# Denominators and values of attention for two graphs at once, constant vectors on VectorE, the final norm on ScalarE and GpSimd, and a new order, in a four-layer graph network

**Profiler page.** The page is one execution under the profiler, slowest core; times in us unless marked ns, Lnnn a source line. Parts: engine busy times, 40 slices in busy tenths (PEclk is TensorE's granted clock), DMA queues, the critical chain, the costliest instruction groups (busy, mean ns, idle before and its releaser), DMA issues.

```text
span 148.2 us, 4235 instructions; the slowest of 8 cores (144.8 to 148.3 us)
## 1 busy us (share of the span) xinstructions
PE 135.0 (91%) x1632; PEld 126.4 (85%) x1632; DVE 110.1 (74%) x299; ACT 101.9 (69%) x340; POOL 60.3 (41%) x100
## 2 busy tenths in 40 slices
PE   5979999999999999999899999999999998949900
PEld 5969999899999999999899999999899997938800
DVE  4060054697679799998988779766889999997883
ACT  3337889979796497729696799987964973931310
POOL 1305139899980396517330806360029030030300
PEclk9986999999999999999999999999999999995985
DMA  2999983000000000000000000000000001002012
GB/s 70 192 287 301 322 249 76 4 2 7 0 4 0 4 0 0 2 4 0 4 0 0 2 4 0 0 0 4 4 0 2 4 0 75 0 0 73 4 57 85
DMA packets 4244, 6.84 MB, mean 46 GB/s; under 512 B 512, under 2 KB 3072, under 8 KB 4096
## 3 DMA queue, kind: packets, MB, share of 16 engines
q1 hardware_dynamic: 4080, 6.56, 15.3%
q10 hardware_dynamic: 144, 0.02, 0.1%
HBM read 5.52 MB, written 1.05 MB: 44 GB/s over the span
## 4 chain that ended last, share of the span: by engine, by line
PE 68%; DVE 25%; ACT 3%; issue 2%; POOL 0%; DVEq 0%; POOLq 0%
PE psum L702 56%; PE psum L705 12%; DVE pT L555 4%; DVE negmax L543 3%; DVE stats L605 2%; DVE row L638 2%; DVE row L630 2%; DVE row L626 1%; DVE inverseT L571 1%; DVE outT L573 1%; ACT w L473 1%; DVE rsquare L617 1%; DVE mv L608 1%; DVE rsquare L615 1%; DVE rstd L619 1%
## 5 line engine op out<-in xcount | busy, mean ns | idle before, releaser
L458 ACT ACTIVATE expS<-psum,negmax 128x128 f32<-128x128 f32 x128 | 36.1, 393 | 6.3 <-DVE negmax L543 6.3
L331 POOL TENSOR_TENSOR loT<-xT,hiT 128x256 fp32r<-128x256 f32 x24 | 17.7, 750 | 33.0 <-ACT hiT L410 32.8
L543 DVE TENSOR_REDUCE negmax<-psum 128x4 f32<-128x512 f32 x32 | 20.6, 683 | 9.9 <-PE psum L702 9.7
L555 DVE SCALAR_TENSOR_TENSOR pT<-adjT,psum 128x512 f32<-128x512 f32 x32 | 21.2, 682 | 5.7 <-PE psum L705 5.6
L705 PE MATMUL psum<-ident,expS 128*128 128x128 f32 x128 | 18.5, 277 | 0.0
L384 POOL TENSOR_TENSOR loT<-outT,hiT 128x256 fp32r<-128x256 f32 x8 | 5.8, 738 | 31.0 <-ACT hiT L499 31.0
L705 PEld LDWEIGHTS psum<-ident,expS 128*128 128x128 f32 x128 | 14.2, 140 | 1.3 <-issue 0.4
L702 PE MATMUL psum<-pT,v 128*32 128x128 f32 x256 | 11.0, 294 | 2.4 <-DVE pT L555 2.4
L410 ACT ACTIVATE hiT<-xT 128x256 fp32r<-128x256 f32 x24 | 9.6, 427 | 5.0 <-DMA xT<-xT_in 3.8
L702 PE MATMUL psum<-pT,picks 128*32 128x128 f32 x256 | 10.8, 291 | 0.0
L425 ACT ACTIVATE qT<-psum,columns 128x256 f32<-128x256 f32 x16 | 8.0, 499 | 3.9 <-PE psum L702 3.8
(11 more groups left out here) (176 smaller groups left out, 397.1 us busy)
## 6 DMA issues: line engine op xcount, KB each, us to landing
xT<-xT_in SPq DMA_DIRECT2D x4, 256.0 KB, 7.9
w<-w_in SPq DMA_DIRECT2D x2, 512.0 KB, 7.4
w<-w_in SPq DMA_DIRECT2D x1, 1024.0 KB, 10.7
w<-w_in SPq DMA_DIRECT2D x1, 769.0 KB, 9.3
out<-row SPq DMA_DIRECT2D x3, 256.0 KB, 2.5
adjT<-adjT_in SPq DMA_DIRECT2D x4, 128.0 KB, 7.8
adj<-adj_in SPq DMA_DIRECT2D x4, 128.0 KB, 7.7
w<-w_in SPq DMA_DIRECT2D x1, 258.0 KB, 5.1
```

The source lines that it names most:

```text
L331: start(eng.tensor_tensor(loT[q][:, n], xT[q][:, n], hiT[q][:, n].bitcast(fp32), ALU.subtract))\
L458: last = start(act(expS[:, t % EXPS, m, :], tiles[:, n, m // G, m % G, :], ACT.Exp, bias=negmax[:, n, m:m + 1]))
L543: start(eng.reduce_max(negmax[:, n, :], tiles[:, n].rearrange("p c g j -> p (c g) j"), axis=AX.X, negate=True)).then_inc(done[kind], 1)
L555: start(eng.scalar_tensor_tensor(out=pT[:, t % OUTS].rearrange("p c g i -> p c (g i)"), in0=merged(adjT[q][:, :, :]), scalar=least, in1=ps ...
```

**Old kernel.**

| | us |
|---|---|
| median of 3 runs | 150.7 (150.17 to 151.34) |
| the profiled execution | 149.85 |
| its span on the core shown | 148.3 |
| spans of the eight cores | 144.8 to 148.3 |
| TensorE busy | 135.0 (91%) |
| weight loads of TensorE | 126.4 (85%) |
| VectorE busy | 110.1 (74%) |
| ScalarE busy | 101.9 (69%) |
| GpSimd busy | 60.3 (41%) |

**Task.**

```python
def l0(x, adj):            # 8 heads of 32
    Q, K, V = x@W_q + b_q, x@W_k + b_k, x@W_v + b_v
    s = Q@K.T/sqrt(32) + x@w_g[:D] + (x@w_g[D:]).T + b_g + log(adj + 1e-9)
    return softmax(s)@V + x
def l1(x, adj):            # one head
    s = where(adj == 0, -1e18, (x@Wq + bq)@(x@Wk + bk).T/16)
    y = x + where(adj == 0, 0, softmax(s))@x@Wc
    return layernorm(y)*gamma + beta
def l2(x, adj):
    f = x@fc_w.T + fc_b
    s = f@q_w.T + q_b + (f@k_w.T + k_b).T + (1 - adj)*-1e9
    return softmax(where(s >= 0, s, 0.01*s))@f + x
def l3(x, adj):            # 8 heads of 32
    q, k, v = x@Wq.T + bq, x@Wk.T + bk, x@Wv.T + bv
    o = softmax(q@k.T/sqrt(32) + log(clip(adj, 1e-8)))@v
    return layernorm(x + o@Wo.T + bo)*gamma + beta
```

**Change tried.**

- The denominators (picks) and the values (v) become tokens of their own, A_sum and A_val, C_sum and C_val. Each takes both graphs of a group, and the denominators of both are one matmul of 256 columns. The last group of layer 3 stays graph by graph. The division is split in two tokens as well: C_inv (transpose, reciprocal, transpose) and C_div (multiplication), on tiles twice as wide.
- Three constant vectors (s_vec 0, 2 and 4) go from TensorE to VectorE (p_vec): each weight tile of 128x256 is multiplied by a vector repeated on all partitions and summed along the row. The weights Wk and Wo in the other orientation, and the repeated vectors, are loaded for it; W2 is no longer loaded. 
- For groups 0, 1 and 2 the last norm reads: VectorE makes a shift, ScalarE scales and shifts (c_norm), GpSimd multiplies by gamma and adds beta (c_gain). The last group stays on VectorE.
- Query and key projections can take two groups at once (512 columns); in the new order layer 0 does this for groups 2 and 3.
- The weights of layer 0 are three tiles with a load each, and x is laid out by group in memory.
- 9 products ahead of the work in place of 12, one more (s_fill) later, and a new ORDER: banks, and the order within each engine, differ throughout.

```diff
-WARM_UP = 12
+WARM_UP = 9
+FILL = [1, 2, 2, 2]
...
+         "C_turn": ["C_mul"], "A_sum": ["A_inv"], "A_val": ["A_div"], "C_sum": ["C_inv"], "C_val": ["C_div"],
...
-        w0 = sb("w0", [P, C, 3 * D + 2])
...
+        W0v, W0q, W0k = sb("w0v", [P, C, D + 2]), sb("w0q", [P, C, D]), sb("w0k", [P, C, D])
...
+        hiT_all, loT_all = (sb(name, [P, GROUPS, C, G, P], fp32r) for name in ("hiT", "loT"))
+        qT_all, kT_all, tT_all = (sb(name, [P, GROUPS, C, G, P]) for name in ("qT", "kT", "tT"))
+        hiT, loT, qT, kT, tT = ([whole[:, q] for q in range(GROUPS)]
+                                for whole in (hiT_all, loT_all, qT_all, kT_all, tT_all))
...
-        turned, inverse, inverseT, outT = (sb(n, [P, 2, w]) for n, w in (("turned", P), ("inverse", C * 4),
-                                                                        ("inverseT", C * P), ("outT", C * P)))
+        turned, inverse, inverseT, outT = (sb(n, [P, 2, w]) for n, w in (("turned", G * P), ("inverse", G * C * R),
+                                                                        ("inverseT", G * C * P), ("outT", G * C * P)))
...
+        def groups_of(kind, q):
+
+            joined = q < LAST and (kind, q + 1, 0) not in plan.rank
+            return range(q, q + 2) if joined else range(q, q + 1)
+
+        def joined_T(whole, kind, q, n):
+
+            groups = groups_of(kind, q)
+            return whole[:, groups[0]:groups[-1] + 1, n].rearrange("p q g i -> p q (g i)")
+
+        def joined_ps(ps, kind, q):
+
+            count = len(groups_of(kind, q))
+            return ps[:, 0:count * G * P].rearrange("p (q m) -> p q m", q=count)
...
+        def products_of(st, q, n):
+
+            return graphs_of(q, n) if st == "C" else list(range(G))
+
+        def unit_of(st, q, g):
+
+            return g if st == "C" and q == LAST else 0
...
-            load(w0[:, :, 2 * D:3 * D + 2], w0_in[:, :, 2 * D:3 * D + 2], w0_loaded["V"])
-            load(w0[:, :, 0:2 * D], w0_in[:, :, 0:2 * D], w0_loaded["QK"])
...
+            load(W0v[:, :, :], w0v_in, w0_loaded["V"])
+            load(W0q[:, :, :], w0q_in, w0_loaded["Q"])
+            load(W0k[:, :, :], w0k_in, w0_loaded["K"])
...
+            load(W2T[:, :, :], w2_in, w2_loaded)
+            load(W1k[:, :, :], w1k_in, w1k_loaded)
+            load(rows[:, :, :].rearrange("p k n -> p (k n)"), rows_in.broadcast_to([P, len(ROWS) * D]), rows_loaded)
...
+            load(W3o[:, :, :], w3o_in, w3o_loaded)
...
+                elif kind == "c_gain":
+                    gate.wait_ge(*end_of("c_norm", q, n))
+                    gate.wait_ge(spread_loaded, 16)
+                    across = lambda name: wide(name).unsqueeze(1).broadcast_to([P, G, D])
+                    link(start(eng.tensor_tensor(row[q][:, :, :], row[q][:, :, :], across("g3"), ALU.mult)))
+                    start(eng.tensor_tensor(row[q][:, :, :], row[q][:, :, :], across("be3"), ALU.add))\
+                        .then_inc(done[kind], 1)
...
+                elif kind == "c_norm":
+                    gate.wait_ge(*end_of("c_zn", q, n))
+                    for at, g in enumerate(graphs_of(q, n)):
+                        ins = start(act(row[q][:, g, :], ps_of["c_O", q, n][:, at * D:(at + 1) * D], ACT.Identity,
+                                        scale=rstd["3"][q][:, g, 0:1], bias=shift[q][:, g:g + 1]))
+                    ins.then_inc(done[kind], 1)
...
+                elif kind in ("A_inv", "C_inv"):
+                    st = kind[0]
+                    at = plan.turn("inv", st, q, n)
+                    turn, count = at % 2, len(products_of(st, q, n))
+                    if at >= 2:
+                        st_, q_, n_ = plan.rings["inv"][at - 2]
+                        for g in products_of(st_, q_, n_):
+                            gate.wait_ge(*end_of("A_res" if st_ == "A" else "c_olo", q_, g))
+                    gate.wait_ge(*end_of(f"{st}_sum", q, n))
+                    sums = turned[:, turn, 0:count * P]
+                    link(start(eng.transpose(sums, ps_of[f"{st}_sum", q, n][:, 0:count * P])))
+                    picked = sums.rearrange("p (g b a) -> p g b a", b=R, a=HD)[:, :, :, 0:C]
+                    ones_over = inverse[:, turn, 0:count * C * R]
+                    link(start(eng.reciprocal(ones_over.rearrange("p (g c b) -> p g b c", c=C, b=R), picked)))
+                    start(eng.transpose(inverseT[:, turn, 0:count * C * P].rearrange("p (b a) -> p b a", a=HD),
+                                        ones_over.unsqueeze(2).broadcast_to([P, count * C * R, HD])))\
+                        .then_inc(done[kind], 1)
                 elif kind in ("A_div", "C_div"):
                     st = kind[0]
-                    turn = out_turn(st, q, n)
-                    ps = ps_of[f"{st}_out", q, n]
-                    at = plan.turn("div", st, q, n)
-                    if at >= 2:
-                        st_, q_, n_ = plan.rings["div"][at - 2]
-                        gate.wait_ge(*end_of("A_res" if st_ == "A" else "c_olo", q_, n_))
-                    gate.wait_ge(*end_of(f"{st}_out", q, n))
-                    link(start(eng.transpose(turned[:, turn, :], ps[:, C * P:(C + 1) * P])))
-                    picked = turned[:, turn, :].rearrange("p (b a) -> p b a", a=32)[:, :, 0:C]
-                    link(start(eng.reciprocal(inverse[:, turn, :].rearrange("p (c b) -> p b c", c=C), picked)))
-                    link(start(eng.transpose(inverseT[:, turn, :].rearrange("p (b a) -> p b a", a=32),
-                                             inverse[:, turn, :].unsqueeze(2).broadcast_to([P, C * 4, 32]))))
-                    start(eng.tensor_tensor(outT[:, turn, :], ps[:, 0:C * P], inverseT[:, turn, :], ALU.mult))\
-                        .then_inc(done[kind], 1)
+                    turn, width = out_turn(st, q, n), len(products_of(st, q, n)) * C * P
+                    gate.wait_ge(*end_of(f"{st}_inv", q, n))
+                    gate.wait_ge(*end_of(f"{st}_val", q, n))
+                    start(eng.tensor_tensor(outT[:, turn, 0:width], ps_of[f"{st}_val", q, n][:, 0:width],
+                                            inverseT[:, turn, 0:width], ALU.mult)).then_inc(done[kind], 1)
...
-                    if k == "3":
-                        gate.wait_ge(spread_loaded, 16)
-                        gate.wait_ge(*end_of("c_centre", q, n))
-                    for at, g in enumerate(graphs):
-                        if k == "1":
+                    if k == "1":
+                        for at, g in enumerate(graphs):
                             ins = start(eng.tensor_scalar(row[q][:, g, :], ps_of["b_ctx", q, n][:, at * D:(at + 1) * D],
                                                           mv["1"][q][:, g, 0:1], rstd["1"][q][:, g, 0:1], ALU.subtract,
                                                           ALU.mult))
-                        else:
+                    elif q < LAST:
+                        ins = start(eng.scalar_tensor_tensor(out=shift[q][:, :], in0=mv["3"][q][:, :, 0], scalar=-1.0,
+                                                             in1=root, op0=ALU.mult, op1=ALU.mult))
+                    else:
+                        gate.wait_ge(spread_loaded, 16)
+                        gate.wait_ge(*end_of("c_centre", q, n))
+                        for g in graphs:
                             ins = start(eng.scalar_tensor_tensor(out=row[q][:, g, :], in0=row[q][:, g, :],
                                                                  scalar=rstd["3"][q][:, g, 0:1], in1=wide("be3"),
                                                                  op0=ALU.mult, op1=ALU.add))
...
+                elif kind == "p_vec":
+                    gate.wait_ge(rows_loaded, 16)
+                    gate.wait_ge((w1k_loaded, w2_loaded, w3o_loaded)[n], 16)
+                    weights, scale = (W1k, W2T, W3o)[n], (SCALE1, 1.0, 1.0)[n]
+                    vectors = (["b1q"], ["q2", "k2"], ["b3v"])[n]
+                    for at, name in enumerate(vectors):
+                        for c in range(C):
+                            total_of = (u1[:, c:c + 1], qk2[:, c, at:at + 1], b3o_part[:, c:c + 1])[n]
+                            ins = start(eng.scalar_tensor_tensor(out=weighed[:, :], in0=weights[:, c, :], scalar=scale,
+                                                                 in1=rows[:, ROWS.index(name), :], op0=ALU.mult,
+                                                                 op1=ALU.mult, accum_out=total_of))
+                            if n or c < C - 1:
+                                link(ins)
+                    if n == 0:
+                        ins.then_inc(done[kind], 1)
+                    elif n == 1:
+                        high, low = (w[:, :, D:D + 2] for w in W2T_split)
+                        link(start(eng.tensor_copy(high, qk2[:, :, :])))
```

(72 more changed lines are left out.)

**Predicted.** TensorE was taken to bound the kernel up to about 110 us, VectorE after. Savings of 3.1 us in the first stage and 2.2 us at the end gave 150.7 - 3.1 - 2.2 = 145.4 us, range 141.8 to 149.6.

**After the run.** The edit saved 2.6% of the run time.

The kernel takes 147.16 us (median of 4 runs, 146.79 to 147.21) against 150.81 us (4 runs, 150.17 to 151.34): a ratio of 0.9741, 95% interval 0.9708 to 0.9774, so 2.3 to 2.9% less (the medians alone give 0.976, inside the interval). The profiled execution took 147.15 us and its slowest core 145.3 us; the eight cores lie at 143.6 to 145.3 us.

What follows compares the result with a forecast made beforehand.

Steps and rivals of the forecast that it cites:

- Constant vectors: In the full TensorE stretch: three constant-vector products leave TensorE, saving 2.9 us of weight loads; VectorE gains sums near 4 us.
- TensorE stage: Up to about 110 us, TensorE busy throughout: 5.1 us less work, 2 given back to VectorE's added 4 us, leaving 3.1.
- Denominators: On TensorE, 7/8 of the pT,picks matmuls become half as many of 256 columns: up to 4.8 us, 2 us taken.
- joined query and key products of two groups: Queries and keys of the last two groups joined on TensorE: saves loads only, 0.2 us.
- Last norm: Centring and scaling of three groups of four leave VectorE: about 4.8 us less, net of three small shift instructions.
- whole end stage: From about 110 us, where VectorE leads: 6.3 us possible, of which the path through both engines keeps 2.2 us.
- ScalarE and GpSimd have room: At the end, ScalarE and GpSimd were said to have room for the norm work leaving VectorE; no cost counted.
- Divisions of two graphs at once: On VectorE, merging the division of two graphs saves part of the fixed cost of inverseT and neighbours, about 1.5 us.
- the danger that the forecast named: Mid-kernel: VectorE's sums and waits for both graphs' products starve TensorE, the new order delays scores: 153 us; slower 0.07.

**Why the prediction was right, and where its sum was too large.**

The forecast was 145.4 us with a range of 141.8 to 149.6, and faster by over 1%. The kernel went from 150.8 to 147.2 us, so range and direction held, and the gain was 3.7 us in place of 5.3. That the sum came so near is in part luck: 2 us counted for the denominators were worth nothing, and 0.9 us of order and start, counted at nothing, came in.

**Main cause.** Two relocations carry most of the gain, each off the engine that leads in its stage: three constant vectors from TensorE to VectorE, and the last norm from VectorE to ScalarE and GpSimd. With the constant vectors alone put back on TensorE the kernel was 2.1 us slower (0.9883 of the time before, against 0.9741), and with the last norm alone put back on VectorE 1.9 us slower (0.9868). With both put back, and the denominators graph by graph, it took 0.994 of the time before: new order, start, joined divisions and loads together are worth 0.9 us. Against the kernel with the denominators graph by graph (0.976, the same session as the others) the two are worth 1.9 and 1.6 us. Together the three parts give 3.0 us where the three singles, the denominators' 0.3 among them, add up to 4.3; the difference lies within the intervals, so an overlap of the parts is not shown.

**Constant vectors: right, with a smaller loss than was guarded against.** The step was that 2.9 us of weight loads leave a full TensorE, and that part comes back because VectorE gets the sums. In 40 to 60 us TensorE's busy time fell from 19.98 us (products on TensorE) to 18.69, while VectorE's rose from 16.12 to 18.77 us and TensorE waited 1.2 us for VectorE's pT. The forecast gave back 2 us of its TensorE stage for this; the 2.1 us measured, of 2.9, give back 0.8. Most of that wait hangs on how long the sums took beside GpSimd: with one GpSimd instruction moved away from them, the sums were shorter and the wait for pT was 0.3 us.

**Denominators: the step that missed.** 2 us were counted for half as many matmuls of twice the columns. They are worth nothing: with the denominators graph by graph again the time was 0.976 of that before (0.9723 to 0.9797). The slip was in a mean: 10.9 us over 256 records is 43 ns, but back to back, in the trace of the kernel before, they go faster, as these rows of its TensorE show:

```profile
30.64 0.62 PE L702 MATMUL psum<-pT,picks 128*32 128x128 f32 x16
31.08 0.62 PE L702 MATMUL psum<-pT,v 128*32 128x128 f32 x16
31.52 0.62 PE L702 MATMUL psum<-pT,picks 128*32 128x128 f32 x16
```

Batches of 16 records start 0.44 us apart, 27.5 ns for a record, and in the kernel after 16 of 256 columns take 0.89 us, 56 ns each: twice the columns, twice the time. A batch of 16 is busy for 0.62 us though the next begins after 0.44, and on this core the last batches, in a stretch of low clock, stand 0.85 us apart; the mean counted both as cost of instructions. What the joined query and key products of two groups are worth (0.2 us in the sum) no run isolates.

**Last norm: right, 1.9 us against 2.2 for the whole end stage, but its relief was cut by a cost that the forecast lacked.** With the norm back on VectorE TensorE waits 1.5 us for the last division, with it on ScalarE and GpSimd 0.5. The forecast said that ScalarE and GpSimd have room, which is true of their time, not of what GpSimd does to VectorE. GpSimd's two passes over the third group's rows (1.26 us each) run beside VectorE's last small instructions, and two of these, of one column, took 0.86 and 1.11 us in place of 0.16, each ending within 0.02 us of the pass beside it. With these two passes left out they took 0.13 and 0.16 us, and the slowest core ended 1.6 us earlier. The weighted sums are lengthened too: one took 1.38 us where the shortest of their shape took 0.42. With GpSimd's neighbouring instruction moved away that sum took 0.82 us and the next 0.42 in place of 0.84. The Trainium skill, "SBUF — State Buffer", section "Who interferes with whom", says that a VectorE instruction with two SBUF inputs contends with a GpSimd instruction that reads SBUF, and that the order of issue decides who blocks. The trace agrees for the small ones: both have two SBUF inputs, started after GpSimd's and ended with them, while mv, with one input, took its usual 0.18 us beside the first pass. The 1.38 us sum ended 0.28 us after the GpSimd instruction beside it (46.83 against 46.55 us), less than its own 0.42, so for the sums a full block is not shown.

**Divisions of two graphs at once: undersized.** 1.5 us of VectorE's time were counted. Per pair of graphs its four instructions went from 2 x (0.31 + 0.21 + 0.45 + 0.42) = 2.8 us to 0.44 + 0.26 + 0.71 + 0.69 = 2.1 us, 0.7 us for each of 7 pairs, 4.8 us. What this is worth in the kernel's time no run isolates. VectorE's total stayed at 110 us in spite of it and of the norm: the sums took 5.2 us, and other instructions with two SBUF inputs became longer, such as rsquare and rstd of two columns, from means of 0.23, 0.22 and 0.16 us to 0.30, 0.31 and 0.24.

**Order and start: not in the sum; an earlier start, most of it lost again behind it.** On the slowest core the first attention scores began at 16.74 us before and at 14.69 after, and over the eight cores at 14.9 to 16.9 us before and 12.2 to 14.7 after. The start shows at the end: in the trace with only the constant vectors put back, the six cores that began them by 13.1 us ended at 144.8 to 145.8 us, the two that began at 14.2 and 14.7 us at 146.7 and 147.1. The kernel before had a low clock there on seven of eight cores; its slowest core and then the eighth, which began the scores at 14.85 us and ended first, at 144.8:

```profile
8.00:16.00 8.00, 7.37 (x48) 7.16 (x48) 2.22 (x5) 4.74 (x15) 1.99 (x5) 0.79 1.02 316
```

```profile
8.00:16.00 8.00, 7.79 (x87) 7.25 (x90) 1.76 (x3) 6.46 (x20) 1.94 (x5) 1.00 1.02 319
```

After, the granted clock there is 1.00 on all cores, but on three of them pairs of product records still begin 0.43 us apart from 8.3 us to 10.4 or 10.8 (the distance of the kernel before at a granted clock of 0.50) where the others have 0.24, and these three end last (145.2 to 145.3 us against 143.6 to 144.7). What the new start alone is worth no run isolates. With the three parts undone the median core was not earlier at the end (147.7 us, against 146.9 for the kernel before in the same session): in 60 to 80 us TensorE was busy 18.35 us of 20 where it had been 19.59, as it waits for VectorE's row and w, and it waited 1.5 us for the last division. The waits in 60 to 80 us stand in the kernel after too, also at 18.35 us. So the danger that the forecast named, an order that starves TensorE in mid-kernel, is there in part, and the earlier scores pay for it. What improved is the slowest core, from a median of 148.9 to 148.1 us. In the kernel before all eight cores wait 1.9 us or 2.0 for pT near 132 us, and on two of them a fall of the granted clock follows; two windows of the slowest core:

```profile
132.00:134.00 2.00, 0.95 (x20) 0.95 (x24) 1.82 (x8) 0.00 (x0) 0.81 (x2) 0.79 0.00 0
134.00:136.00 2.00, 2.00 (x45) 2.00 (x41) 1.38 (x5) 0.00 (x0) 0.00 (x0) 0.50 0.34 127
```

0.50 is the level of 1.2 GHz. The batches of 16 stand 0.85 us apart there in place of 0.44, and the two cores with this fall ended at 148.2 and 148.3 us where the other six lay at 144.8 to 146.7. In the kernel after, the waits there are 0.5 us at most, and on its slowest core the clock stays at 1.00 until TensorE has done its work. That the shorter wait is the reason was not tested by itself.

**What to carry to other kernels.**

Take the cost of a matmul from the distance between starts in a full stretch, not from busy time over count; if it follows the columns, joining matmuls saves nothing. Moving work off the leading engine pays, but look which engine leads right behind it, for there the gain is cut. Compare how long the cores took from a common point on, here the first scores, before an order is called better: an earlier start can hide waits behind it. GpSimd time isn't free beside VectorE: keep its SBUF instructions away from VectorE's two-input ones on the path, above all the short ones at the end, two of which here ended only with the GpSimd instruction beside them.

**What the runs showed of the hardware.**

A one-column instruction of VectorE with two SBUF inputs took 1.11 us in place of 0.16 beside a GpSimd pass of 1.26 us, and ended with it. Four denominators of 32 output lanes each in different quadrants go at 27.5 ns a record for 128 columns and 56 ns for 256, with no fixed part that joining would save. A wait of TensorE of 1.9 us near 132 us came on all eight cores, and a fall of its clock to half behind it on two; those two ended 1.5 us or more behind the other six. And between 8 and 11 us pairs of product records stood 0.43 us apart on three cores whose granted clock read 1.00, where the five others had 0.24.
